# V blocks placed through DRAM by DMA, both layer norms applied on ScalarE, and a new order of work on every engine

### Which function is being tuned?

```python
mod = (silu(c) @ wmod).reshape(8, 6, 1, 128)
sa, ca, ga, sb, cb, gb = (mod[:, k] for k in range(6))
ga = sign(ga) * max(abs(ga), 0.25)                    # gb likewise
h = layernorm(x) * (1 + ca) + sa
Q, K, V = split_heads(h @ W_qkv.T)                    # 16 heads of 8
scores = where(abs(q - k) <= 32, Q @ K.T / sqrt(8), -inf)
x = x + ga * (softmax(scores) @ V) @ W_o.T
h = layernorm(x) * (1 + cb) + sb
s = sigmoid(h @ gate_weight.T)
w = s at the top 2 of (s + bias) inside the top 2 groups, divided by their sum
y = sum over e of w[e] * (silu(h @ gate_proj[e].T) * (h @ up_proj[e].T)) @ down_proj[e].T
out = x + gb * y
```

### Which lines change?

V's projection moves into the same bank as Q's, right behind it. One ScalarE copy brings V to `v_sb`; a DMA stores it to a DRAM buffer `v_spill`, and four DMAs read it back into the blocks of `v_bd`, of which there are now two. So that this read is contiguous, tokens are held in another order: token 8r+k stands at row r of block k, by strides in the writing of `h_t` and the reading of Q and K, and V's weights are laid out by group. Both norms are applied by ScalarE as `x * rstd + shift`, with GpSimd computing the shift from the mean; VectorE applied them before. The order of each engine's work is new: TensorE takes the second half of the values of batch i-1 behind the first scores of batch i, VectorE takes both expert activations ahead of the second block maximum, the statistics of the first norm are taken two batches ahead, and ScalarE keeps Q and V and applies that norm at the end of a step. The last batch's ending is ordered likewise.

```diff
+VB = 2
+BY_ROW = [[1, NKB], [NKB, KB]]
...
-        v_bd = sb("v_bd", [128, NKB, NHG, VW])
+        v_sb = sb("v_sb", [128, G, NT, NHG * DH])
+        v_bd = sb("v_bd", [128, VB, NKB, NHG, VW])
...
+            def place_values(b):
+
+                wait(sp, v_kept, b, 1, 1)
+                sp.dma_start(v_spill[b % VB].rearrange("g (t p) d -> p (g t) d", p=128),
+                             v_sb[:].rearrange("p g t d -> p (g t) d")).then_inc(v_spilled, 16)
+                wait(sp, v_spilled, b, 16, 16)
+                wait(sp, pv_ps, b - VB, PARTS, PARTS)
+                for g in range(G):
+                    sp.dma_start(v_bd[g * KB:(g + 1) * KB, b % VB, :, :, g * DH:(g + 1) * DH]
+                                 .rearrange("p k h d -> p (k h) d"),
+                                 v_spill[b % VB, g].rearrange("(r k) (h d) -> r (k h) d", k=NKB, h=NHG))\
+                      .then_inc(v_ready, 16)
...
-                if i + 2 < B:
-                    load_x(i + 2)
+                if i + 3 < B:
+                    load_x(i + 3)
+                if pre:
+                    place_values(i + 1)
                 if ffn:
                     wait(sp, out_ready, i - 2, 1, 1)
-                if ffn:
                     store(i - 2, slice(0, NT))
...
-            def norm_scale(b, var, mv, veps, step_done, rs, used, ready):
+            def norm_scale(b, var, mv, veps, negm, step_done, rs, rs_done, used, sh, ready):
 
                 wait(pool, var, b, NT, NT)
                 nc.gpsimd.tensor_scalar(veps[:], mv[:, :, 1], EPS, None, ALU.add).then_inc(step_done, 1)
-                wait(pool, step_done, b, 1, 1)
+                wait(pool, ready, b, 1, 0)
+                nc.gpsimd.tensor_scalar(negm[:], mv[:, :, 0], -1.0, None, ALU.mult).then_inc(step_done, 1)
+                wait(pool, step_done, b, 2, 2)
                 wait(pool, used, b, NT, 0)
-                nc.gpsimd.tensor_tensor(rs[:], veps[:], minus_half[:], ALU.pow).then_inc(ready, 1)
+                nc.gpsimd.tensor_tensor(rs[:], veps[:], minus_half[:], ALU.pow).then_inc(rs_done, 1)
+                wait(pool, rs_done, b, 1, 1)
+                nc.gpsimd.tensor_tensor(sh[:], negm[:], rs[:], ALU.mult).then_inc(ready, 1)
...
             def step(i, pre, tail, ffn):
-                if tail:
-                    scale_wo(i - 1)
                 if ffn:
                     weigh_experts(i - 2, 0)
                 if tail:
                     scale_x1(i - 1)
-                if pre and i > 0:
-                    scale_x(i + 1)
                 if ffn:
                     weigh_experts(i - 2, 1)
                 if tail:
                     low_part(i - 1)
+                if i + 2 < B:
+                    scale_x(i + 2)
                 if ffn:
                     add_output(i - 2)
+                scale_wo(i)
...
+            def normalise(b, xs, rs, sh, sh_ready, xn, ready):
+
+                wait(act_e, sh_ready, b, 1, 1)
+                for t in range(NT):
+                    nc.scalar.activation(xn[:, t, :], xs[:, t, :], ACT.Identity, scale=rs[:, t:t + 1],
+                                         bias=sh[:, t:t + 1]).then_inc(ready, 1)
+
+            def norm1_apply(b):
+                wait(act_e, xt_ps, b, 1, 0)
+                normalise(b, x_sb[:, b % XBUF], rstd1, shift1, shift1_ready, xn1, xn1_ready)
+
+            def apply_norm2(i):
+                wait(act_e, h2t_ps, i, 1, 0)
+                normalise(i, x1[:, i % 2], rstd2, shift2, shift2_ready, xn2, xn2_ready)
+
             def modulate_x(b):
 
                 wait(act_e, xt_ps, b, 1, 1)
-                wait(act_e, v_ps, b, 1, 0)
-                nc.scalar.activation(h_t[:], ps[:, W0, 0:S], ACT.Identity, scale=mod[:, CA, b:b + 1],
+                wait(act_e, qv_ps, b, 1, 0)
+                nc.scalar.activation(view(h_t[:, 0:1], BY_ROW), ps[:, W0, 0:S], ACT.Identity, scale=mod[:, CA, b:b + 1],
                                      bias=mod[:, SA, b:b + 1]).then_inc(h_ready, 1)
 
             def keep_q(b):
-                wait(act_e, q_ps, b, 1, 1)
+                wait(act_e, qv_ps, b, 1, 1)
                 wait(act_e, scores_ps, b, QT * NHG, 0)
-                nc.scalar.activation(q_sb[:], ps[:, W0, 0:S], ACT.Copy).then_inc(q_ready, 1)
+                nc.scalar.activation(q_sb[:], view(ps[:, W0, 0:1], BY_ROW), ACT.Copy).then_inc(q_ready, 1)
 
             def keep_v(b):
 
-                wait(act_e, v_ps, b, 1, 1)
-                wait(act_e, pv_ps, b, PARTS, 0)
-                for source in range(NSRC):
-                    for g in range(G):
-                        dst, src = value_block(source, g)
-                        last = nc.scalar.activation(dst, src, ACT.Copy)
-                last.then_inc(v_ready, 1)
+                wait(act_e, qv_ps, b, 1, 1)
+                wait(act_e, v_spilled, b, 16, 0)
+                nc.scalar.activation(v_sb[:], view(ps[:, W0, S:S + 1], [[NHG * DH, G], [D, NT], [1, NHG * DH]]), ACT.Copy)\
+                  .then_inc(v_kept, 1)
...
                     tanh_gate(i - 2, 0)
+                exponentials(i, 0, 0)
                 if tail:
                     keep_on(i - 1)
-                exponentials(i, 0, 0)
                 exponentials(i, 0, 1)
-                if i > 0:
-                    keep_v(i)
                 if ffn:
                     tanh_gate(i - 2, 1)
                 if tail:
+                    apply_norm2(i - 1)
                     modulate_h2(i - 1)
+                if ffn:
+                    keep_act_t(i - 2, 0)
+                    keep_act_t(i - 2, 1)
+                if tail:
+                    route_input(i - 1)
+                if pre:
+                    modulate_x(i + 1)
                 if i < 2:
-                    modulate_x(i + 1)
                     keep_gates(2 * i)
                 if i == 0:
                     split_weights()
-                if ffn:
-                    keep_act_t(i - 2, 0)
-                if ffn:
-                    keep_act_t(i - 2, 1)
-                if tail:
-                    route_input(i - 1)
+                if tail:
+                    high_part(i - 1)
                 exponentials(i, 1, 0)
-                if pre and i >= 2:
-                    modulate_x(i + 1)
                 exponentials(i, 1, 1)
                 if i < 2:
                     keep_gates(2 * i + 1)
                 if pre:
                     keep_q(i + 1)
+                    keep_v(i + 1)
+                if i + 2 < B:
+                    norm1_apply(i + 2)
...
-            def project_qk(b):
+            def project_qkv(b):
                 wait(pe, h_ready, b, 1, 1)
+                if b == 1:
+                    pe.wait_ge(gate_row_ready, 2)
                 wait(pe, ex_ready, b - 2, 1, 1)
                 nc.tensor.matmul(ps[:, W2, 0:S], wqkv_sb[:, 1], h_t[:], start=True, stop=True).then_inc(k_ps, 1)
-                nc.tensor.matmul(ps[:, W0, 0:S], wqkv_sb[:, 0], h_t[:], start=True, stop=True).then_inc(q_ps, 1)
-
-            def project_v(b):
-
-                wait(pe, h_ready, b, 1, 1)
-                wait(pe, o_ready, b - 1, 2, 2)
+                nc.tensor.matmul(ps[:, W0, 0:S], wqkv_sb[:, 0], h_t[:], start=True, stop=True)
                 for t in range(NT):
-                    last = nc.tensor.matmul(ps[:, OB, t * D:(t + 1) * D], h_t[:, t * 128:(t + 1) * 128],
+                    last = nc.tensor.matmul(ps[:, W0, S + t * D:S + (t + 1) * D], h_t[:, t * 128:(t + 1) * 128],
                                             wqkv_sb[:, 2], start=True, stop=True)
-                last.then_inc(v_ps, 1)
+                last.then_inc(qv_ps, 1)
...
                 wait(pe, probs_ready, i, PARTS, t * NPAIR + pair + 1)
                 if t == 0 and pair == 0:
-                    wait(pe, v_ready, i, 1, 1)
+                    wait(pe, v_ready, i, G * 16, G * 16)
+                    wait(pe, o_ready, i - 1, 2, 2)
...
                 if tail:
+                    weigh_values(i - 1, 1, 0)
+                    weigh_values(i - 1, 1, 1)
+                if ffn:
+                    up(i - 2, 0)
+                if tail:
                     transpose_o(i - 1)
-                if i > 0:
-                    project_v(i)
-                if ffn:
-                    up(i - 2, 0)
-                if tail:
-                    transpose_on(i - 1)
                 subtract_max(i, 0, 0)
                 subtract_max(i, 0, 1)
                 if tail:
+                    transpose_on(i - 1)
                     output_projection(i - 1)
                 if ffn:
                     up(i - 2, 1)
                 weigh_values(i, 0, 1)
                 if tail:
                     transpose_x1(i - 1)
+                if ffn:
+                    transpose_act(i - 2, 0)
+                    transpose_act(i - 2, 1)
+                if tail:
+                    logits(i - 1)
+                if pre:
+                    transpose_x(i + 1)
                 if i < 2:
```

(133 more changed lines are left out.)

8 lines of the change are left out of this document (removed).

### Where does the old version spend its time?

How to read it: one execution, slowest core, us unless ns; L and a number is a source line. 1 busy time by engine, 2 the same in 40 slices (tenths; PEclk the granted TensorE clock), 3 DMA queues, 4 the chain that set the end, 5 groups by cost and what they waited for, 6 DMA issues and landing times.

```text
span 192.3 us, 5025 instructions
## 1 busy us (share of the span) xinstructions
PE 156.4 (81%) x1948; PEld 130.5 (68%) x1948; DVE 139.5 (73%) x382; ACT 100.7 (52%) x263; POOL 46.3 (24%) x77
## 2 busy tenths in 40 slices
PE   1696996899976999599869987798779977975854
PEld 1595985699755877488558866686659756954643
DVE  2444546557869797979978896979697959765862
ACT  3172182936394538553866366744855394533320
POOL 5010000301053025212323223320531143224030
PEclk9999998559999999999999999999999999999987
DMA  5900000000000020001000110000000000000001
GB/s 141 312 11 3 0 0 5 27 3 2 3 0 3 0 57 1 2 3 55 3 3 3 30 28 0 2 3 27 3 0 3 27 5 0 6 27 0 0 0 55
DMA packets 5831, 4.12 MB, mean 21 GB/s; under 512 B 816, under 2 KB 5424, under 8 KB 5808
## 3 DMA queue, kind: packets, MB, share of 16 engines
q1 hardware_dynamic: 5664, 3.80, 6.8%
q10 hardware_dynamic: 144, 0.00, 0.0%
HBM read 2.76 MB, written 1.05 MB: 20 GB/s over the span
## 4 chain that ended last, share of the span: by engine, by line
PE 54%; DVE 20%; issue 16%; ACT 4%; POOL 4%; DMA 1%; DVEq 0%; POOLq 0%; ACTq 0%
PE ps L553 11%; PE ps L584 8%; PE ps L644 7%; DVE blkmax L813 7%; PE ps L568 5%; DVE gate_a L905 4%; POOL act_w L325 3%; PE ps L622 3%; DVE act L909 3%; PE ps L637 3%; PE ps L532 2%; PE ps L692 2%; PE ps L623 2%; PE ps L624 2%; PE ps L533 2%
## 5 line engine op out<-in xcount | busy, mean ns | idle before, releaser
L813 DVE TRANSPOSE_TENSOR_REDUCE blkmax<-ps 128x44 f32<-128x1408 f32 x16 | 26.4, 1650 | 17.2 <-PE ps L560 17.2
L325 POOL TENSOR_TENSOR act_w<-act,cw 128x512 f32<-128x512 f32 x15 | 15.7, 1045 | 67.5 <-issue 48.7
L584 PE MATMUL ps<-probs,v_bd 128*36 128x64 f32 (+2 forms) x640 | 25.2, 238 | 7.0 <-ACT v_bd L399 7.0
L584 PEld LDWEIGHTS ps<-probs,v_bd 128*36 128x36 f32 x640 | 23.2, 121 | 11.3 <-issue 11.1
L399 ACT ACTIVATE v_bd<-ps 32x64 f32<-32x64 f32 x128 | 27.5, 215 | 1.8 <-PE ps L540 0.4
L437 ACT ACTIVATE probs<-ps 128x704 f32<-128x704 f32 x32 | 23.0, 755 | 6.9 <-PE ps L568 6.6
L553 PEld LDWEIGHTS ps<-q_sb,k_bd 32*128 32x128 f32 x640 | 22.3, 212 | 4.7 <-issue 2.4
L553 PE MATMUL ps<-q_sb,k_bd 32*128 32x96 f32 (+2 forms) x640 | 24.5, 300 | 0.9 <-ACT probs L437 0.9
L637 PE MATMUL ps<-con,act_w 128*128 128x128 f32 x64 | 10.3, 284 | 11.4 <-POOL act_w L325 5.7
L450 ACT ACTIVATE tanh_g<-ps 128x512 f32<-128x512 f32 x16 | 9.6, 598 | 17.6 <-PE ps L624 16.6
L568 PE MATMUL ps<-shift,quad_ones 128*128 128x384 f32 x64 | 16.8, 387 | 1.7 <-DVE shift L831 0.7
(11 more groups left out here) (96 smaller groups left out, 271.6 us busy)
## 6 DMA issues: line engine op xcount, KB each, us to landing
x_sb<-x SPq DMA_DIRECT2D x8, 128.0 KB, 3.2
out<-out_sb SPq DMA_DIRECT2D x7, 128.0 KB, 1.9
wgu_sb<-w_gu SPq DMA_DIRECT2D x1, 512.0 KB, 3.9
wm_sb<-wmod SPq DMA_DIRECT2D x1, 256.0 KB, 3.7
wd_sb<-w_down SPq DMA_DIRECT2D x1, 256.0 KB, 4.9
con<-consts SPq DMA_DIRECT2D x1, 244.0 KB, 3.4
wqkv_sb<-wqkv SPq DMA_DIRECT2D x1, 192.0 KB, 3.5
wm_sb<-wmod SPq DMA_DIRECT2D x1, 128.0 KB, 2.7
```

Of the source, the lines that this page charges most:

```text
L325: nc.gpsimd.tensor_tensor(act_w[:, t, :].rearrange("p (e i) -> p e i", e=E), act[:, t, :].rearrange("p (e i) -> p e i", e=E), view(cw[:, t ...
L584: last = nc.tensor.matmul(ps[p0:p0 + VW, OB, c0 + lo * KB:c0 + (hi + 1) * KB], v_bd[:, kb, hg, :], view(probs[:, t, hg, at:at + 1], [[-(QB ...
L813: nc.vector.tensor_reduce(blkmax[:, t, :, live(t):live(t) + LIVE], view(ps[:, 0, live(t) * KB:live(t) * KB + 1], [[BANK, NHG], [KB, LIVE], ...
```

### How long did it take before?

| | before |
|---|---|
| median time of 2 runs | 194.23 us (193.47 to 194.98) |
| the profiled execution's own time | 194.15 us |
| its span in the profile | 192.3 us |
| mean granted TensorE clock | 0.965 |
| TensorE matmul (PE) busy | 156.4 us, 81% |
| VectorE (DVE) busy | 139.5 us, 73% |
| ScalarE (ACT) busy | 100.7 us, 52% |
| GpSimd (POOL) busy | 46.3 us, 24% |
| chain that ended last | PE 54%, DVE 20%, issue 16%, ACT 4%, POOL 4%, DMA 1% |

### What was predicted before the run?

The prediction took a loop through all engines, via ScalarE's V copies, to bound the kernel. Saving 1.4 to 1.6 us per batch, some 9.5 over six to seven batches, took 194.2 to about 184.7; it predicted 184.5 us, range 179 to 191.

### Faster or slower?

New time over old: 0.9231, so faster.

| | before | after |
|---|---|---|
| median time | 194.95 us (193.47 to 195.85, 10 runs) | 180.12 us (178.79 to 181.92, 11 runs) |
| ratio | | 0.9231, 95% interval 0.9192 to 0.927 |
| profiled execution, its span | 194.15, 192.3 us | 181.82, 180.0 us |
| TensorE busy | 156.4 us, 81% | 153.7 us, 85% |
| VectorE busy | 139.5 us | 128.3 us |

The kernel is 7.7% faster.

What follows compares the result with a forecast made beforehand.

Steps and rivals of the forecast that it cites:

- Faster, 184.5 us, between 179 and 191: Whole kernel: 194.2 us less some 9.5 over six to seven batches; chance 0.86 of faster by over 2%.
- the loop before the change: Steady batch of 20.15 us: V's 16 ScalarE copies, 3.61 us, hold the second tanh and the chain behind it.
- 18.5 to 18.8 us per batch, 1.4 to 1.6 less: Steady batch after the change, limited by VectorE's dependent work: 15.1 us busy, plus gaps and waits.
- the waits: VectorE in a steady batch: 1.5 to 2 us waiting for tanh and for the routing input.
- TensorE hardly limits it: Steady batch: TensorE's 17.25 us busy hardly limits the batch; VectorE's dependent work does.
- Head and tail change little: Kernel's ends: GpSimd's shift chain gains two small steps of 0.22 us, the tail's norm of 1.35 us shortens.
- V through DRAM takes some 7 us of the 10 it has: V's store and loads: 2.0 and 2.9 us transfer medians, some 7 us in all, about 10 before the values need them.
- The way to 200 us: V's DRAM path three times as slow: some 3 us more wait per batch; slower by over 2% had chance 0.05.

### Why was the prediction right in direction and range, and where it failed?

The measured outcome, 194.95 to 180.12 us, comes from a steady batch that fell from 20.15 to 17.10 us. Its main cause is an order on VectorE that the other parts make usable: the second expert activation (`gate_a`, then `act`) now runs ahead of the second block maximum of 1.64 us instead of behind it. Swapping these two back, and nothing else, gave 205.05 us (197.91 at the least) and, in the execution that was profiled, 20.94 us per batch: 2.39 from the later activation and 1.45 from a lower clock of TensorE behind it. The new order works only since the tanh that the activation reads is ready by then: with V's 16 ScalarE copies put back ahead of it alone, a batch took 19.44 us and the kernel 199.94 (195.58 at the least). And the room on VectorE comes from the norms: with both norms put back on VectorE alone the kernel took 186.96 us. The parts don't add up. V by DMA alone, in the kernel before, made it slower (202.12 us, 198.94 at the least, 20.59 per batch), and V and the norms together in the old order left a batch at 19.95 us at the full clock (204.98 us in all).

**"Faster, 184.5 us, between 179 and 191": held.** 180.12 us lies in the range, near its lower end; the gain forecast was 9.5 us and the gain measured 14.8. That it held is in part luck: the reason given for the time before was wrong (next paragraph), a steady batch saved twice what was forecast, and the head, the first two batches and the tail, slower by 1.62 us together, took a little of it back.

**The step that failed: the loop before the change was said to run through the 16 copies of V, the tanh behind them holding gate_a.** The tanh ended at 98.68 us, the block maximum at 98.97 and the norm's pass behind it at 99.46; gate_a, the VectorE operation that reads this tanh, ran at 99.37. VectorE was not waiting for the tanh, it was still busy with work put ahead of gate_a. With V by DMA alone in the kernel before, the tanh ended 2.92 us ahead of gate_a, and gate_a still started 9.86 us into the batch, against 9.85. The row of a long ScalarE group ahead of a late tanh was taken for the hold without asking when the consumer was free.

**"18.5 to 18.8 us per batch, 1.4 to 1.6 less": mis-sized.** The sum gave VectorE 15.1 us of work, 1.5 of gaps between dependent operations and 1.5 to 2 of waits for the tanh and the routing's input; these terms add up to 18.1 to 18.6, a little less than was forecast from them. Its work is 15.48 us, but all that is not work comes to 17.10 - 15.48 = 1.62 us. The term that failed is the waits: VectorE's timeline of that batch has one of 0.40 us for the output projection and one of 0.15 for the second down matmuls, and lists no other; that leaves 1.07 for gaps. The saving was 3.05 us per batch, twice the forecast.

**"TensorE hardly limits it": half right.** TensorE is busy for 16.45 of the 17.10 us; the forecast took its 17.25 us of before for what it still needs, but that busy time fell too. The chain of a batch passes from the output projection to the second down matmul on TensorE almost without a gap, and from there through VectorE's routing, block maximum, shift and normalisation of o. Both bind, by turns. Putting the second half of the weighted values ahead of the scores again, alone, cost 0.73 us per batch (186.26 us in all), half of the 1.37 that they take on the chain, since VectorE is not free when the scores end.

**"Head and tail change little": true of their sum, not of each.** The first block maximum starts at 14.60 us instead of 12.84. The chain there has two small GpSimd steps more (0.58 us with their gaps), passes of ScalarE for the norm (0.89 against 0.61) and for `h_t` written with a stride (0.82 against 0.57), and Q's copy now waits for V's matmuls and stands ahead of the scores (about 0.7). The first two batches take 1.45 us more, for which no run singles out a cause, and the tail 1.59 less.

**"V through DRAM takes some 7 us of the 10 it has": held.** The store is issued at 102.07 us and takes 2.3 us from issue to landing. The four loads are issued from 104.35 to 107.04 and take 2.8 us each, so the last lands at about 109.2 by these medians, 7.1 us after the store's issue, and the values need it at 112.17, 10.1 us after it. The way to 200 us, with the small pieces three times as slow, did not come about.

### What carries over to other kernels?

Before a long group on one engine is called the hold, look at when the engine that waits for its result came free: here that alone told that removing 3.61 us per batch would bring nothing in the old order. When work is taken off an engine's queue, ask which instruction on the consumer's side can then be moved ahead, and try the two together, since each alone may even cost. Here an engine that takes its work in order did better with the work first that starts another engine's chain (the activation, which starts GpSimd and TensorE), and then the long reduction whose result is needed later: 2.39 us per batch before any effect of the clock.

### What did the runs show of the hardware that was not expected?

TensorE's granted clock reacts to small changes of order. With the activation behind the block maximum, TensorE sat idle for 1.48 us in each steady batch, and in the 2 us from 110 the clock then read 0.50, half speed or 1.2 GHz. Four shift matmuls took 1.63 us there and 0.95 after. The kernel before, with idle times of 0.91 us at the like place, kept 1.00 through its steady batches. But the idle time alone does not tell: with V and the norms moved in the old order the same 1.48 us stood in two batches in a row, one at 0.92 and one at 1.00. The Trainium skill (TensorE: Matmul & The Clock Gate, in its Part 1 on the HAM clock gate) says that the gate knows only two levels, chosen by how busy TensorE has been; the 0.50 and 1.00 of the rows agree, and values between them can be read as averages over the stretch. In five of the six variants the profiled execution has a lower mean clock than the kernel after (0.905 to 0.932 against 0.953), which adds to what their order costs at the full clock; only the one with the norms back on VectorE has a higher one, 0.991. What decides between them is not shown.

VectorE's passes stretch beside GpSimd. Two shift products took 1.64 us while GpSimd's weighting of 1.04 us ran, and 0.76 without it; two passes of the norm took 1.34 us beside it, and 0.57 without. The Trainium skill (SBUF — State Buffer, Who interferes with whom) has VectorE operations with two inputs in SBUF contend with a GpSimd instruction that reads SBUF, and those in a two-port mode contend with GpSimd too; the rows agree. In the new order the weighting falls under the block maximum, which reads PSUM and keeps its 1.64 us.

A strided write costs ScalarE: `h_t` in the new token order took 0.82 us in the head and 0.57 in natural order, for the same 256 columns. Q's copy with a strided read of PSUM stayed at 0.39 us.
